# One merged norm, eight gelu buffers and shares spread by DMA in a fused token, attention and expert kernel

## The chip, the cores and the metric

The kernel runs on one core of a Trainium2 chip. The metric is the device time of one execution in microseconds; the median of 3 runs of the kernel before is 560.4 us (559.72 to 561.01).

## What is computed

2048 tokens with 64 features pass four stages, each added to a running sum h: a tree of small embeddings per token, four layers of linear attention with a feed-forward part, 30 iterations of a small gated map, a decoder attention with decays, and at last a mixture of eight experts, of which each token uses two. Every stage gets a norm of h. The end, which the change touches, is this:

```python
h = h + _L1_ffn_ref(_layernorm(h, axis=-1), gamma, beta, Wr, br, W1, b1, W2, b2)

def _layernorm(x, axis=-1, eps=1e-05):
    m = jnp.mean(x, axis=axis, keepdims=True)
    v = jnp.var(x, axis=axis, keepdims=True)
    return (x - m) / jnp.sqrt(v + eps)

def _L1_ffn_ref(x, gamma, beta, Wr, br, W1, b1, W2, b2):   # E = 8, K = 2, D = 64, H = 128
    mu = jnp.mean(x, axis=-1, keepdims=True)
    var = jnp.mean(jnp.square(x - mu), axis=-1, keepdims=True)
    xn = (x - mu) * jax.lax.rsqrt(var + EPS) * gamma + beta
    logits = jnp.einsum('bsd,de->bse', xn, Wr) + br
    top_vals, top_idx = jax.lax.top_k(logits, K)
    w = jax.nn.softmax(top_vals, axis=-1)
    w_full = jnp.einsum('bsk,bske->bse', w, jax.nn.one_hot(top_idx, E, dtype=w.dtype))
    y = jnp.zeros(x.shape[:-1] + (DOUT,), x.dtype)
    for e in range(E):
        h = jax.nn.gelu(jnp.einsum('bsd,dh->bsh', xn, W1[e]) + b1[e], approximate=False)
        y_e = jnp.einsum('bsh,hd->bsd', h, W2[e]) + b2[e]
        y = y + y_e * w_full[..., e, None]
    return y
```

So two norms stand in a row ahead of the experts, the second with gamma and beta. All experts are computed for all tokens, and each result is multiplied by the token's share, which is zero for six of the eight.

## The kernel before

**Layout.** Features lie on the partitions: the first 1024 tokens on partitions 0 to 63, the second 1024 on 64 to 127 (`HALVES`), so that a tile is 128 x 1024, worked in two chunks of 512 columns (`NCH`, `CH`). Each engine has its own instruction list, in the order written by hand; engines wait for each other by semaphores, and nothing is reordered. f32 matmuls run as two instructions each in the profile.

**A norm** (`ln` in the blocks of TensorE, ScalarE and VectorE, L605 to L618, L919 to L933, L1185 to L1196): per chunk a matmul with a centring matrix, Square on ScalarE, a matmul with an averaging matrix, Ln and Exp on ScalarE (this gives rstd), then the product with rstd on VectorE and, where there are gamma and beta, a multiply-add. Norm `N9 + 2` writes x, norm `N9 + 3` reads it and writes xn with gamma and beta (L821, L822, L1032, L1033, L1367 to L1370).

**Routing** (L823 to L826, L1371 to L1413): eight small matmuls give the logits of 16 tiles of 128 tokens with tokens on the partitions; VectorE adds the bias, takes the largest eight and their indices tile by tile, forms the two picks, and with Exp of the gap from ScalarE the share of each expert. The shares are split into three bf16 parts, turned by eight TensorE transposes (48 rows), copied out to `share_T`, and then a matmul per (expert, chunk) with a 0/1 matrix `pick_b` spreads one expert's row over the 64 partitions of each half (L848). `pick_b` is a bf16 copy of the constant `pick_expert`, made at L1170 during the tree stage.

**The expert loop.** v = 0 to 15 counts (expert, chunk). Per v there are two up matmuls (`up(u)`, one for each half, K = 64, output into bank u % 4), two gelus on ScalarE into `act_h` (four buffers, L1041), two down matmuls (one for each half, 64 output partitions, both into bank 4 + v % 2, L856), the spreading matmul into bank 6 + v % 2 and its copy by ScalarE to `share_w` (L1046). VectorE adds the bias and multiplies with the share (L1418) and adds the result to `hres` (L1422). TensorE's order per v is: spreading matmul, ups of v + 1, downs of v. Ups 0 to 3 come ahead of the transposes. Down v waits for the add of v - 2, which frees its bank; gelu waits for the down that frees its buffer. At the end `hres` is turned (L863), copied out by ScalarE (L1049) and stored by SP (L481).

**Queues.** SP issues the loads of the start, the id tables of the tree stage through a DRAM table `id_dram` (L462, L468), the weights of each attention layer, and then nothing until the final store. Constants are loaded on ScalarE's queue at the start (L873).

## Time and profile before

| | |
|---|---|
| median of 3 runs | 560.4 us |
| the profiled execution | 560.25 us |
| its span, first to last instruction | 558.4 us |
| TensorE busy | 470.8 us, 84% |
| VectorE busy | 343.4 us, 61% |
| ScalarE busy | 349.0 us, 62% |
| GpSimd busy | 151.0 us, 27% |
| mean granted TensorE clock | 0.942 of full |
| DMA moved | 13.74 MB, nearly all before 70 us |

Times in the profile are microseconds from the first instruction. PE is TensorE's matmul, PEld its weight load, DVE VectorE, ACT ScalarE, POOL GpSimd, SP the sync engine. Matmuls are pipelined and their ends are modelled, so distances between starts tell more than durations. The span is 1.85 us shorter than the execution's time; what lies around it is the same for both kernels' sums.

### The profile page before, as it was taken

The numbers are of one execution on the slowest core, as the hardware profiler recorded it, in microseconds if no ns is written. First come the engines' busy times: TensorE is split into PE (matmuls) and PEld (weight loads), VectorE is DVE, ScalarE is ACT, GpSimd is POOL, SyncE is SP. The second block draws the span as 40 slices with busy tenths as digits, with TensorE's granted clock in tenths as the row PEclk, the third lists the DMA queues.
The fourth block names the chain that finished last, engine by engine and source line by source line (L and its number), as shares of the span: only waits on it lengthen the run. The fifth ranks groups of instructions, "written<-read, shape, count | busy, mean of one in ns | idle before, by whom it ended". The sixth has DMA issues, their size and how long they took to land.

```text
span 558.4 us, 9420 instructions
## 1 busy us (share of the span) xinstructions
PE 470.8 (84%) x2716; PEld 288.9 (52%) x2719; DVE 343.4 (61%) x906; ACT 349.0 (62%) x925; POOL 151.0 (27%) x153
## 2 busy tenths in 40 slices
PE   2299967778789789886999999999999899966995
PEld 1143313342442534523988888888888455522221
DVE  2357642472642724624889898989898387436564
ACT  1035652447536464475999999999999463053774
POOL 5600303200000000000677777777777000000000
PEclk9999995899969989698999999999999899996998
DMA  7566100000000000000000000000000000000001
GB/s 266 129 201 200 47 0 1 0 2 16 14 17 14 0 17 14 0 0 0 1 0 0 0 0 0 0 0 0 0 0 0 1 2 1 1 0 1 1 1 38
DMA packets 12337, 13.74 MB, mean 25 GB/s; under 512 B 2913, under 2 KB 11937, under 8 KB 12065
## 3 DMA queue, kind: packets, MB, share of 16 engines
q1 hardware_dynamic: 11664, 11.79, 7.1%
q10 hardware_dynamic: 144, 1.62, 0.8%
q0 software_dynamic: 512, 0.13, 0.3%
q8 instruction: 9, 0.15, 0.1%
q14 instruction: 8, 0.06, 0.0%
HBM read 12.95 MB, written 0.59 MB: 24 GB/s over the span
## 4 chain that ended last, share of the span: by engine, by line
issue 43%; PE 27%; POOL 18%; DVE 5%; ACT 3%; DMA 3%; POOLq 1%; SPq 0%; ACTq 0%
PE ps L514 26%; POOL f_rstd_sb L508 17%; POOL wide L500 1%; DMA wt<-weights 1%; DMA space<-id_dram 1%; ACT squares L892 1%; ACT logs L897 1%; POOLq L507 1%; ACT logs L925 0%; ACT rstd L927 0%; POOLq L505 0%; DVE top_i L1380 0%; DVE space L1061 0%; DVE act_h L1058 0%; DVE norm_tmp L1064 0%
## 5 line engine op out<-in xcount | busy, mean ns | idle before, releaser
L508 POOL TENSOR_TENSOR f_rstd_sb<-f_sumsq,minus_half 128x4 f32<-128x4 f32 x120 | 120.9, 1007 | 211.2 <-DVE f_sumsq L1296 211.2
L514 PE MATMUL ps<-ct,space 128*128 128x128 f32 x480 | 90.7, 312 | 3.9 <-ACT space L985 1.3
L1064 DVE SCALAR_TENSOR_TENSOR space<-ps,f_c_gain,space 128x128 f32<-128x128 f32 x240 | 73.1, 346 | 17.7 <-ACT space L975 10.8
L514 PEld LDWEIGHTS ps<-ct,space 128*128 128x128 f32 x480 | 67.7, 191 | 16.4 <-ACT space L985 9.6
L514 PE MATMUL ps<-f_w,space 128*128 128x128 f32 x480 | 74.4, 278 | 0.0
L985 ACT ACTIVATE space<-space 128x128 f32<-128x128 f32 x240 | 67.9, 309 | 2.8 <-DVE space L1064 0.4
L514 PEld LDWEIGHTS ps<-f_w,space 128*128 128x128 f32 x480 | 64.3, 195 | 0.0
L980 ACT ACTIVATE f_squares<-ps 128x128 f32<-128x128 f32 x240 | 61.6, 278 | 2.0 <-PE ps L514 1.5
L975 ACT ACTIVATE space<-ps,f_c 128x256 f32<-128x256 f32 x120 | 55.5, 462 | 3.8 <-PE ps L514 1.2
L727 PE MATMUL ps<-ct,space 128*128 128x128 f32 x240 | 52.2, 299 | 1.2 <-DVE space L1058 1.2
L1296 DVE TENSOR_REDUCE f_sumsq<-f_squares 128x4 f32<-128x260 f32 x120 | 49.7, 414 | 2.0 <-ACT f_squares L980 2.0
L514 PE MATMUL ps<-squares,ct 128*128 128x512 f32 x80 | 44.6, 659 | 7.5 <-ACT squares L892 3.9
L1058 DVE TENSOR_TENSOR space<-ps,f_rstd_sb 128x256 f32<-128x256 f32 x120 | 49.8, 415 | 0.8 <-POOL f_rstd_sb L508 0.8
L921 ACT ACTIVATE squares<-ps 128x512 f32<-128x512 f32 x26 | 15.5, 595 | 40.3 <-PE ps L514 40.3
L1058 DVE TENSOR_TENSOR norm_tmp<-ps,rstd 128x512 f32<-128x512 f32 x22 | 15.2, 691 | 41.3 <-ACT rstd L927 41.3
L514 PEld LDWEIGHTS ps<-squares,ct 128*128 128x128 f32 x80 | 13.5, 202 | 34.2 <-ACT squares L921 20.6
L514 PE MATMUL ps<-x,ct 128*128 128x512 f32 x40 | 23.6, 697 | 5.1 <-DVE x L1058 4.6
L1058 DVE TENSOR_TENSOR act_h<-ps,decay 128x512 f32<-128x512 f32 x32 | 21.3, 685 | 9.5 <-PE ps L514 9.5
L925 ACT ACTIVATE logs<-ps,eps_col 128x512 f32<-128x512 f32 x26 | 17.7, 681 | 14.8 <-PE ps L514 14.8
L514 PE MATMUL ps<-hn,lb 64*128 64x512 f32 x64 | 20.4, 683 | 7.6 <-DVE hn L1061 7.6
L727 PEld LDWEIGHTS ps<-ct,space 128*128 128x128 f32 x240 | 24.5, 141 | 4.3 <-DVE space L1058 1.6
L1064 DVE SCALAR_TENSOR_TENSOR x<-ps,lb,x 128x512 f32<-128x512 f32 x8 | 6.0, 751 | 32.8 <-PE ps L514 32.8
(234 smaller groups left out, 715.7 us busy)
## 6 DMA issues: line engine op xcount, KB each, us to landing
space<-id_dram SPq DMA_DIRECT2D x5, 768.0 KB, 6.3
wide<-id_dram SPq DMA_DIRECT2D x3, 768.0 KB, 10.5
ct<-consts ACTq DMA_DIRECT2D x1, 1578.0 KB, 6.9
wt<-weights SPq DMA_DIRECT2D x1, 1150.0 KB, 9.5
la<-layer_a SPq DMA_DIRECT2D x4, 225.5 KB, 2.5
lb<-layer_b SPq DMA_DIRECT2D x4, 194.5 KB, 2.5
space<-id_dram SPq DMA_DIRECT2D x3, 256.0 KB, 4.3
wide<-id_dram SPq DMA_DIRECT2D x3, 256.0 KB, 4.5
```

Of the source, the lines that this page charges most:

```text
L500: nc.gpsimd.memset(wide[:, :], 0.0).then_inc(pool_zeroed, 1)
L508: nc.gpsimd.tensor_tensor(f_rstd_sb[:, g, :], f_sumsq[:, g, :], minus_half[:, :], ALU.pow).then_inc(f_rstd, 1)
L514: return nc.tensor.matmul(o, l, r, start=start, stop=stop, **kw)
L727: last = nc.tensor.transpose(state_ps(g)[:, k * P:(k + 1) * P], half_group(f_tok, g, k), C("ident"))
L921: A_(chunk(squares, c), bank(c), ACT.Square).then_inc(ln_squared, 1)
L925: order.did(A_(chunk(logs, c), bank(2 + c), ACT.Ln, bias=eps_col[:, 0:1]))
L975: A_(group(f_tanh, t), state_ps(t), ACT.Tanh, bias=f_c[:, 0:1], scale=1.0 / NORM_GAIN).then_inc(f_tanh_ready, 1)
L980: A_(f_squares[:, 4 * g + 2 * k:4 * g + 2 * k + 2, 0:D], centred(k).rearrange("p (h d) -> p h d", h=HALVES), ACT.Square).then_inc(f_square ...
L985: A_(half_group(f_gate, t, k), half_group(f_mid, t, k), ACT.Silu, scale=1.0 / NORM_GAIN).then_inc(f_gate_ready, 1)
L1058: return V.tensor_tensor(o, a, b, op)
L1064: return V.scalar_tensor_tensor(out=o, in0=a, scalar=s, in1=b, op0=op0, op1=op1)
L1296: V.tensor_reduce(f_sumsq[:, g, :], f_squares[:, 4 * g:4 * g + 4, :], AX.X, ALU.add).then_inc(f_summed, 1)
```

## The change

Three things change, all but one in the stage of the experts.

- The norm ahead of the experts is computed once. With v the variance of h, the norm of the norm has rstd (v(1 + eps) + eps^2)^-0.5, so Ln gets scale 1 + eps and bias eps^2 (`eps_sq_col`), and the second norm's instructions are gone on TensorE, ScalarE and VectorE.
- `moe_h` has eight gelu buffers (`act_h` and four chunks of `space`). TensorE's order becomes: ups 0 to 5, down 0, ups 6 and 7, down 1, then the transposes, then per v from 2 on: down v, ups of v + 2.
- The shares aren't split. Eight f32 transposes (16 rows) go to banks 6 and 7, ScalarE and VectorE copy one chunk each to `share_T` (f32). For expert 0 two f32 matmuls with `pick_first` spread the shares and ScalarE copies them. For experts 1 to 7 SP stores the 16 x 1024 table to `share_dram` and reads it back with 14 transfers, one per expert and half, each of one 4 KB row to 64 partitions, into `wide`, which is free by then; VectorE waits for both of an expert's transfers. ScalarE's copies and the matmuls of these experts are gone.

The constant `pick_expert` (1024 columns) becomes `pick_first` (128), and the cast to `pick_b` and the memset of `share_T` go.

```diff
--- before.py
+++ after.py
@@ -59,7 +59,7 @@
     ("head_mask", HEADS), ("diff", P), ("causal", P), ("pos_row", P), ("pos_left", 1),
-    ("vocab", 3), ("pick_expert", E * P), ("iota_e", E),
+    ("vocab", 3), ("pick_first", P), ("iota_e", E),
 ]
@@ -130,6 +130,7 @@
         eps_col = sb("eps_col", [P, 1])
+        eps_sq_col = sb("eps_sq_col", [P, 1])
         ids_T = sb("ids_T", [P, COLS], BF16)
@@ -215,7 +216,6 @@
         dv_tok = view(4, D)
-        pick_b = sb("pick_b", [P, E * P], BF16)
         slope_neg = sb("slope_neg", [P, 1])
@@ -245,11 +245,11 @@
         share = sb("share", [P, NT, E])
-        share_rest = sb("share_rest", [P, NB, HALVES * E])
-        share_parts = sb("share_parts", [P, NB, 3, HALVES * E], BF16)
-        share_T = view(1).bitcast(BF16)[:, 0:COLS]
+        share_T = view(1)
         share_w = view(2, CH)
         y_part = view(3, CH)
+        share_wide = [chunk(wide[:, k * COLS:(k + 1) * COLS], c) for k in range(E - 1) for c in range(NCH)]
+        moe_h = [act_h[:, k, :] for k in range(4)] + [chunk(space[:, k, :], c) for k in (5, 6) for c in range(NCH)]
         out_tok = view(4, P)
@@ -344,6 +344,8 @@
         share_T_ready = sem("share_T_ready")
+        share_row_out = sem("share_row_out")
+        share_in = [sem("share_in_%d" % e) for e in range(1, E)]
         share_w_ps = sem("share_w_ps")
@@ -395,6 +397,7 @@
+        share_dram = nc.dram_tensor("share_dram", (HALVES, E, COLS), F32).ap()
         id_dram = nc.dram_tensor("id_dram", (HALVES, SLOTS, COLS), BF16).ap()
@@ -476,6 +479,13 @@
                 sp.dma_start(lb[:, :], layer_b[i]).then_inc(layer_b_in, 16)
+            sp.wait_ge(share_T_ready, NCH)
+            sp.dma_start(share_dram.rearrange("h e t -> (h e) t"), share_T[0:HALVES * E, :]).then_inc(share_row_out, 16)
+            sp.wait_ge(share_row_out, 16)
+            for e in range(1, E):
+                for half in range(HALVES):
+                    sp.dma_start(wide[half * D:(half + 1) * D, (e - 1) * COLS:e * COLS], share_dram[half, e, :].partition_broadcast(D)) \
+                        .then_inc(share_in[e - 1], 16)
             sp.wait_ge(final_tok, NCH)
@@ -819,7 +829,6 @@
             ln(N9 + 2, hres)
-            ln(N9 + 3)
             pe.wait_ge(hn_ready, (2 * LAYERS + 2) * NCH)
@@ -833,30 +842,36 @@
-            for u in range(4):
-                up(u)
-            pe.wait_ge(share_ready, 1)
-            for j in range(NB):
-                last = nc.tensor.transpose(ps[:, 5, :].bitcast(BF16)[0:3 * 2 * E, j * P:(j + 1) * P],
-                                           share_parts[:, j, :, :].rearrange("p k e -> p (k e)"), ident_b[:, :])
-            last.then_inc(share_turned, 1)
-            pe.wait_ge(share_T_ready, 2)
-            for v in range(E * NCH):
-                e, c = v // NCH, v % NCH
-                if v >= 2:
-                    pe.wait_ge(share_w_ready, v - 1)
-                mm(bank(6 + v % 2), pick_b[:, e * P:(e + 1) * P], chunk(share_T, c)).then_inc(share_w_ps, 1)
-                for u in (2 * v + 2, 2 * v + 3):
-                    if 4 <= u < len(units):
-                        up(u)
+            def down(v):
+                e = v // NCH
                 if v >= 2:
...
                     last = mm(ps[half * D:(half + 1) * D, 4 + v % 2, :], W("moe_w2")[:, e * D:(e + 1) * D],
-                              act_h[:, (2 * v + half) % 4, :])
+                              moe_h[(2 * v + half) % 8])
                 last.then_inc(m_down, 1)
+
+            for u in range(6):
+                up(u)
+            down(0)
+            for u in range(6, 8):
+                up(u)
+            down(1)
+            pe.wait_ge(share_ready, 1)
+            for j in range(NB):
+                last = nc.tensor.transpose(ps[0:HALVES * E, 6 + j // 4, (j % 4) * P:(j % 4 + 1) * P],
+                                           share[:, 2 * j:2 * j + 2, :].rearrange("p h e -> p (h e)"), C("ident"))
+            last.then_inc(share_turned, 1)
+            pe.wait_ge(share_T_ready, NCH)
+            for c in range(NCH):
+                mm(bank(6 + c), C("pick_first")[0:HALVES * E, :], chunk(share_T, c)[0:HALVES * E, :]).then_inc(share_w_ps, 1)
+            for v in range(2, E * NCH):
+                down(v)
+                for u in (2 * v + 4, 2 * v + 5):
+                    if u < len(units):
+                        up(u)
             for c in range(NCH):
@@ -920,17 +935,19 @@
-            def ln_root(n, c):
+            def ln_root(n, c, twice=False):
+
                 act.wait_ge(ln_var, n * NCH + (c + 1))
-                order.did(A_(chunk(logs, c), bank(2 + c), ACT.Ln, bias=eps_col[:, 0:1]))
+                order.did(A_(chunk(logs, c), bank(2 + c), ACT.Ln, bias=(eps_sq_col if twice else eps_col)[:, 0:1],
+                             scale=1.0 + EPS if twice else 1.0))
                 order.wait()
...
-            def ln(n):
+            def ln(n, twice=False):
                 for c in range(NCH):
...
                 for c in range(NCH):
-                    ln_root(n, c)
+                    ln_root(n, c, twice)
@@ -1029,21 +1046,21 @@
-            ln(3 + 2 * LAYERS)
-            ln(4 + 2 * LAYERS)
+            ln(3 + 2 * LAYERS, twice=True)
             act.wait_ge(gap_ready, 1)
...
                 act.wait_ge(m_up, u + 1)
-                if u >= 4 and u % 2 == 0:
-                    act.wait_ge(m_down, v - 1)
-                A_(act_h[:, u % 4, :], bank(u % 4), ACT.Gelu, bias=W("moe_b1")[:, e:e + 1]).then_inc(m_gelu, 1)
-                if u % 2 == 1:
-                    act.wait_ge(share_w_ps, v + 1)
-                    if v >= 2:
-                        act.wait_ge(m_added, v - 1)
-                    A_(share_w[:, v % 2, :], bank(6 + v % 2), ACT.Copy).then_inc(share_w_ready, 1)
+                if u >= 8 and u % 2 == 0:
+                    act.wait_ge(m_down, v - 3)
+                A_(moe_h[u % 8], bank(u % 4), ACT.Gelu, bias=W("moe_b1")[:, e:e + 1]).then_inc(m_gelu, 1)
+                if u == 7:
+                    act.wait_ge(share_turned, 1)
+                    A_(chunk(share_T, 0)[0:HALVES * E, :], bank(6)[0:HALVES * E, :], ACT.Copy).then_inc(share_T_ready, 1)
+                    for c in range(NCH):
+                        act.wait_ge(share_w_ps, c + 1)
+                        A_(share_w[:, c, :], bank(6 + c), ACT.Copy).then_inc(share_w_ready, 1)
             for c in range(NCH):
@@ -1064,6 +1081,7 @@
             order.did(V.memset(eps_col[:, :], EPS))
+            order.did(V.memset(eps_sq_col[:, :], EPS * EPS))
             dve.wait_ge(weights_in, 16)
@@ -1167,7 +1185,6 @@
                     TS(heads_neg[:, :], W("slope_heads"), -1.0, None, ALU.mult, ALU.bypass).then_inc(slopes_ready, 1)
-                    V.tensor_copy(pick_b[:, :], C("pick_expert")).then_inc(slopes_ready, 1)
             normal(N_UNITS - 1)
@@ -1365,9 +1382,7 @@
             for c in range(NCH):
-                ln(N9 + 2, c, x, ln_in)
-            for c in range(NCH):
-                ln(N9 + 3, c, xn, hn_ready, gamma=W("moe_gamma"), beta=W("moe_beta"))
+                ln(N9 + 2, c, xn, hn_ready, gamma=W("moe_gamma"), beta=W("moe_beta"))
             dve.wait_ge(logits_ps, 1)
@@ -1394,28 +1409,19 @@
             order.wait()
-            order.did(TT(share[:, :, :], share_1[:, :, :], share_2[:, :, :], ALU.add))
-
-            order.wait()
-            whole = share[:, :, :].rearrange("p (j h) e -> p j (h e)", h=HALVES)
-            rest = share_rest[:, :, :]
-            order.did(V.tensor_copy(share_parts[:, :, 0, :], whole))
-            order.wait()
-            order.did(TT(rest, whole, share_parts[:, :, 0, :], ALU.subtract))
-            order.wait()
-            order.did(V.tensor_copy(share_parts[:, :, 1, :], rest))
-            order.wait()
-            TT(share_parts[:, :, 2, :], rest, share_parts[:, :, 1, :], ALU.subtract).then_inc(share_ready, 1)
-
-            V.memset(share_T[:, :], 0.0).then_inc(share_T_ready, 1)
+            TT(share[:, :, :], share_1[:, :, :], share_2[:, :, :], ALU.add).then_inc(share_ready, 1)
             dve.wait_ge(share_turned, 1)
-            dve.wait_ge(share_T_ready, 1)
-            V.tensor_copy(share_T[0:3 * 2 * E, :], ps[:, 5, :].bitcast(BF16)[0:3 * 2 * E, :]).then_inc(share_T_ready, 1)
+            V.tensor_copy(chunk(share_T, 1)[0:HALVES * E, :], bank(7)[0:HALVES * E, :]).then_inc(share_T_ready, 1)
             for v in range(E * NCH):
...
                 dve.wait_ge(m_down, v + 1)
-                dve.wait_ge(share_w_ready, v + 1)
-                order.did(STT(y_part[:, v % 2, :], bank(4 + v % 2), W("moe_b2")[:, e:e + 1], share_w[:, v % 2, :], ALU.add, ALU.mult))
+                if e == 0:
+                    dve.wait_ge(share_w_ready, v + 1)
+                    gate = share_w[:, c, :]
+                else:
+                    dve.wait_ge(share_in[e - 1], 16 * HALVES)
+                    gate = share_wide[v - NCH]
+                order.did(STT(y_part[:, v % 2, :], bank(4 + v % 2), W("moe_b2")[:, e:e + 1], gate, ALU.add, ALU.mult))
                 order.wait()
@@ -1470,8 +1476,7 @@
-    c["pick_expert"] = np.concatenate([(p[:, None] % E == e) & (p[:, None] // E % HALVES == p[None, :] // D)
-                                       & (p[:, None] < 3 * HALVES * E) for e in range(E)], 1)
+    c["pick_first"] = (p[:, None] == p[None, :] // D * E)
     c["iota_e"] = np.broadcast_to(np.arange(E)[None, :], (P, E))
...

```

## Rows read from the trace of the kernel before

**Rows 1.** Chain that ended last, expert stage: start us, us, what.

```profile
513.77 14.59 PE ps L514 x49
```

**Rows 2.** Timeline, one expert step: start us, us, engine, line, operation.

```profile
537.85 0.39 PE L514 MATMUL ps<-space,pick_b 128*128 128x512 bf16 x1
...
537.96 0.75 DVE L1064 SCALAR_TENSOR_TENSOR space<-ps,wt,space 128x512 f32<-128x512 f32 x1 [0.91 <-PE ps L514]
...
538.17 1.13 PE L514 MATMUL ps<-space,wt 64*128 64x512 f32 x4
...
538.27 0.60 ACT L1046 ACTIVATE space<-ps 128x512 f32<-128x512 f32 x1
...
538.75 0.69 DVE L1058 TENSOR_TENSOR hres<-hres,space 128x512 f32<-128x512 f32 x1
...
539.23 1.08 PE L514 MATMUL ps<-act_h,wt 128*64 128x512 f32 x4
...
539.33 1.27 ACT L1041 ACTIVATE act_h<-ps,wt 128x512 f32<-128x512 f32 x2 [0.46 <-PE ps L514]
...
540.24 0.39 PE L514 MATMUL ps<-space,pick_b 128*128 128x512 bf16 x1
```

**Rows 3.** Timeline of the two norms, same columns.

```profile
493.93 0.69 DVE L1058 TENSOR_TENSOR x<-ps,rstd 128x512 f32<-128x512 f32 x1 [3.55 <-ACT rstd L927]
...
496.88 1.98 PE L514 MATMUL ps<-squares,ct 128*128 128x512 f32 x4
...
499.32 0.69 DVE L1058 TENSOR_TENSOR norm_tmp<-ps,rstd 128x512 f32<-128x512 f32 x1 [3.46 <-ACT rstd L927]
...
501.88 2.06 PEld L514 LDWEIGHTS ps<-wt,space 128*128 128x128 f32 x16 [3.86 <-DVE space L1061]
```

**Rows 4.** Timeline, routing, and the start of down 14.

```profile
503.98 3.42 PE L514 MATMUL ps<-space,wt 64*128 64x512 f32 x8
...
507.38 1.27 ACT L1041 ACTIVATE act_h<-ps,wt 128x512 f32<-128x512 f32 x2
...
509.88 0.29 DVE L1058 TENSOR_TENSOR share<-share 128x128 f32<-128x128 f32 x1
...
512.49 0.68 DVE L1413 COPY space<-ps 48x1024 bf16<-48x1024 bf16 x1 [0.60 <-PE ps L840]
...
548.78 0.20 PEld L514 LDWEIGHTS ps<-act_h,wt 128*64 128x64 f32 x4 [0.76 <-issue]
```

**Rows 5.** Busy by engine, granted clock, DMA share and rate, 502 to 513 us.

```profile
502.00:513.00 11.00, 6.45 (x32) 3.92 (x32) 7.85 (x65) 2.77 (x4) 0.00 (x0) 0.72 0.00 1
```

**Rows 6.** Timeline, the last transposes.

```profile
552.95 0.66 PE L863 MATMUL ps<-ct,hres 128*128 128x128 f32 x4 [0.84 <-DVE hres L1058]
```

**Rows 7.** DMA issues: tile, queue, count, KB each, us to landing.

```profile
space<-id_dram SPq DMA_DIRECT2D x5, 768.0 KB, 6.3
...
ct<-consts ACTq DMA_DIRECT2D x1, 1578.0 KB, 6.9
...
space<-id_dram SPq DMA_DIRECT2D x3, 256.0 KB, 4.3
...
id_dram<-ids_T SPq DMA_DIRECT2D x2, 32.0 KB, 1.5
```

**Rows 8.** Timeline of the start: eighth gather, VectorE taking the ids.

```profile
13.19 0.94 POOL L490 DMA_INDIRECT ids<-id_table,idx  x1 [0.30 <-issue]
...
16.85 0.22 DVE L1112 CAST ids_b<-ids 128x128 bf16<-128x128 int32 x1
```

**Rows 9.** Timeline, VectorE behind the cast of pick_b.

```profile
54.38 0.75 DVE L1064 SCALAR_TENSOR_TENSOR norm_tmp<-ps,tree_bias,rstd 128x512 f32<-128x512 f32 x1 [1.22 <-ACT rstd L901]
```

**Rows 10.** Timeline of ScalarE, first key Exp of attention layers 2, 3, 4.

```profile
149.19 0.69 ACT L942 ACTIVATE space<-ps,k_neg 128x512 f32<-128x512 f32 x1 [4.62 <-DVE k_neg L1061]
...
187.18 0.69 ACT L942 ACTIVATE space<-ps,k_neg 128x512 f32<-128x512 f32 x1 [4.62 <-DVE k_neg L1061]
...
223.98 0.69 ACT L942 ACTIVATE space<-ps,k_neg 128x512 f32<-128x512 f32 x1 [4.62 <-DVE k_neg L1061]
```

## The prediction

> **What bounds the kernel now.** I read the chain of work that ended last first, because it says which engine holds the end. From 513.77 us on it is one run of TensorE pieces [rows 1]; the reader is to see that no other engine stands between them. Next comes the timeline of one step of the expert loop, that is one (expert, column chunk) pair, v of 16 [rows 2]. Two starts of the bf16 spreading matmul lie 540.24 - 537.85 = 2.39 us apart: 0.32 us to the up pair, 1.06 to the down pair, 1.01 to the next spreading matmul. In the same 2.39 us ScalarE works 1.27 + 0.60 us and VectorE 0.75 + 0.69 us, so both wait for TensorE: a bound by TensorE's issue, 16 steps long. Ahead of it, 489 to 513 us, nothing is bound by an engine's rate; there the engines hand one tile to the next, and the timeline is read for what ends each wait [rows 3, 4]. The granted clock averages 0.72 from 502 to 513 us [rows 5], between the full 2.4 GHz and half of it, after idle stretches of TensorE: the eight instructions of the first four ups take 3.42 us [rows 4] where four take 1.13 at full clock [rows 2].
>
> **One norm for two.** The second norm repeats the first, stage for stage: first product with rstd at 493.93, its twin at 499.32, 5.39 us later [rows 3]. The merged norm keeps the first one's matmuls and roots (same Ln and Exp shapes, another scale and bias) and takes the second one's tail: product, gamma and beta, twice, 499.32 to the router's first weight load at 501.88. So the router starts at 493.93 + 2.56 = 496.49: a gain of 5.39 us, all on the path, since nothing else runs there.
>
> **Tail of the routing.** The last sum of the shares ends at 509.88 + 0.29 = 510.17 now, so at 504.78. The three-way bf16 split behind it (four instructions) and the memset go; that would bring the transposes forward, but it isn't what ends last any more. TensorE now has work queued ahead of them: ups 4 to 7 and downs 0 and 1. ScalarE's first gelu moves from 507.38 to 501.99 [rows 4], at 0.635 us each: gelu 0 done 502.6, gelu 1 503.3, gelu 3 504.5. Up 4 waits for gelu 0, up 5 for gelu 1 (503.3; some 0.9 long, an estimate just under half of the 1.98 us of [rows 3]; to 504.2), down 0 to 505.2, ups 6 and 7 to 506.3, down 1 to 507.3, by the pairs of [rows 2]. Then eight f32 transposes, of which four take 0.66 us [rows 6], some 1.2: 508.5. The copy out, split over two engines, takes about 0.68 by the wider one now [rows 4]. Call its end T = 509.2. This is later than shares alone would allow, but 8 ups and 2 downs are then behind.
>
> **From T to the steady loop.** The first spreading matmul, now f32, costs half of a 1.98 us four-instruction group [rows 3], 1.0; copy 0.60, product 0.75, add 0.69 [rows 2], so add 0 ends at T + 3.15 and down 2, which needs its bank, starts at T + 3.2. Add 1 ends at T + 4.6. Down 2, ups 8 and 9, down 3, ups 10 and 11 bring TensorE to T + 7.3. In the meantime SP stores the table of shares and reads it back. SP has nothing else queued but the final store, which waits for work after 550 us. A 32 KB store lands in 1.5 us; 64 KB I take at 1.7 (bounds 1.5 and 3.0). Expert 1 needs two transfers of 256 KB. One alone lands in 4.3, one of 768 KB in 6.3 [rows 7]; both together, 512 KB, 5.2 to 5.3. So expert 1's shares stand at T + 7.1 (bounds 5.5, if the 256 KB figure holds for the pair, and 8.5, if the pair lands only at the 6.3 us of the 768 KB one). VectorE waits for them from T + 4.6, in order, with everything behind it; add 2 ends at T + 8.55 and down 4 starts at T + 8.6, 1.3 us later than TensorE could. The later tables: 512 KB per expert, by the slope of [rows 7] (512 KB in 2.0 us) far inside the 4.1 us that an expert takes. So the DMA shows once, at expert 1.
>
> The Trainium skill, page "SBUF — State Buffer", section "Door 1: The DMA port swizzle", says that a transfer to 64 partitions reaches half of the ports and measured 196 GB/s at 1 MiB; by it 512 KB take an estimated 2.7 us. No transfer of the trace goes to 64 partitions. By that rule expert 1 stands some 0.7 us later and the sum is 0.7 us more; seven experts would need 19 us, still ahead of use.
>
> **The loop.** Without the spreading matmul a step is 2.39 - 0.32 = 2.07 us on TensorE. ScalarE (1.27) and VectorE (1.44) stay below, and eight gelu buffers put the gelus two steps ahead of their use; they are worth nothing in the steady loop, since gelus didn't bind there before either. Bounds of the step: if the change from ups to downs cost nothing, each pair would take what one full f32 matmul of 512 columns takes, about 0.86 (two of them 1.98 with the tail of the last [rows 3]), so 1.7 in all; 2.39 if something other than the spreading matmul fills its 0.32. I take 2.07, since the two pairs' own distances are read directly; at 1.7 the sum would be 3.7 us less, which is the low end of my range. Down 14 then starts at T + 8.6 + 10 x 2.07 = T + 29.3 = 538.5; now it starts at 548.78 [rows 4]. From there to the end nothing changes. Gain 10.3 us, the norm's 5.39 included.
>
> **The start.** The constants shrink from 1578 KB by 448 KB (896 columns). They land 6.9 us after issue [rows 7], so 448/1578 of 6.9 us, 2.0, is the upper end. But behind it stands the gather of ids: the eighth is issued at 13.19 and VectorE takes the ids at 16.85 without idling [rows 8], so between nothing and a few tenths can come through. I take 0.3 (bounds 0 and 2.0). The cast of the spreading table ran on VectorE ahead of an idle 1.22 us [rows 9]; its removal is hidden by that and worth nothing. One memset of a column at the start: nothing.
>
> **The sum.** The profiled run took 560.25 us (span 558.4), within 0.2 of the median of the runs, 560.4, so it is used as it is: 560.25 - 10.3 - 0.3 = 549.6 us.
>
> **Rivals.**
> 1. The clock. Idle stretches of TensorE are followed by stretches at half clock [rows 5]. If picks, downs 2 and 3 and their ups run so, they take 7.1 instead of 4.1 us and down 4 starts up to 2.6 us later; a shift of the start can also move half-clock stretches in the attention layers, where equal layers took 187.18 - 149.19 = 38.0 and 223.98 - 187.18 = 36.8 us [rows 10]. With the 2.6 us, which already stand beyond the wait for the DMA, 552.2. Against it: TensorE has ups and downs to do where it now idles behind the first four ups. The other way round, a layer regains 1.2 and the start 1: 547.4.
> 2. Issue paces the loop: the step stays at 2.39. Ten steps at 0.32 more: 552.8. Against it: instructions go too, not only columns.
> 3. The transfers serialize at their full landing time, the side where the change loses: 14 x 4.3 = 60 us after the store, expert 7 at 571 instead of 550, some 581 us in all. It decides once an expert's 512 KB take over 5.6 us (94 GB/s: store landed at 511, last table needed at 549.9 for no gain). For it: every pair must be finished before its expert, and each half is a transfer of its own. Against it: 768 KB cost only 2 us more than 256 [rows 7]. The Trainium skill, page "DMA: Bandwidth & Descriptors", section "Rules for kernel authors", says that two transfers to disjoint partition halves serialize on the same engines and advises one transfer over 128 partitions; no row shows such a pair, and only a price well above that of the bytes would make it this rival.
> 4. The change doesn't do what it says: the transfers aren't ready and the restart stays late enough to give back all: 560.
>
> **Chances.** Forecast 0.62 (its own range 547.8 to 551.5); rival 1 slow side 0.16, fast side 0.07; rival 2 0.08; rival 3 0.05; rival 4 0.02. The range is 546.0 to 554.5: it takes in rivals 1 and 2 and the bounds of the DMA term. A measurement of this kernel can tell about 0.2% from no change. Faster 0.93, same 0.02, slower 0.05.
>
> **What would show it.** The router's first weight load 2.56 us behind the first product with rstd, at about 496, and only one norm's instructions ahead of it. Transposes right behind down 1; VectorE idle some 2.5 us before the product of v = 2, released by a DMA, and never again; starts of up pairs 2.07 us apart after that at clock 1.00; ScalarE idle about 0.8 us a step; the out tail unchanged. Wrong would be: idle time before products of later experts with a DMA as its end (rival 3), steps of 2.39 (rival 2), a clock of 0.5 behind T (rival 1).

## The result and the profile after

The changed kernel takes 550.5 us in the median (549.5 to 551.2) beside 560.1 for the kernel before on the same chip, a ratio of 0.983 with a 95% interval of 0.980 to 0.985. The forecast was 549.6. The profiled execution took 550.54 us with a span of 548.7, the same 1.85 us around it, so its timeline can be laid beside the sum.

For all that follows I cut the span in two at the first matmul of the norm ahead of the experts. What lies ahead of it I call the front, the rest the stage. Before, the stage begins at 489.57 [rows 3] and lasts 558.4 - 489.57 = 68.8 us. After, it begins at 488.36 and lasts 60.3: of the gain 8.5 us lie in the stage and 1.2 in the front. The sum had 10.3 and 0.3.

Timeline of the changed kernel, from the norm to the start of the steady loop. The columns are start, duration, engine and line, output and inputs, count, and in brackets the idle time ahead with what ended it. Answers to [rows 3, 4].

```profile
488.36 1.99 PE L524 MATMUL ps<-hres,ct 128*128 128x512 f32 x4
...
492.72 0.69 DVE L1075 TENSOR_TENSOR norm_tmp<-ps,rstd 128x512 f32<-128x512 f32 x1 [3.56 <-ACT rstd L944]
...
495.29 3.29 PE L524 MATMUL ps<-wt,space 128*128 128x16 f32 x16 [3.13 <-DVE space L1078]
...
504.42 0.29 DVE L1075 TENSOR_TENSOR share<-share 128x128 f32<-128x128 f32 x1
...
507.35 1.04 PE L864 MATMUL ps<-ct,share 128*16 128x128 f32 x8
...
508.43 0.68 DVE L1414 COPY space<-ps 16x512 f32<-16x512 f32 x1 [3.72 <-PE ps L864]
...
509.14 0.33 SPq L483 DMA_DIRECT2D share_dram<-space  x1
...
511.06 8.80 SPq L487 DMA_DIRECT2D wide<-share_dram  x14
...
512.55 5.86 PE L524 MATMUL ps<-space,wt 128*64 128x512 f32 x16 [1.41 <-DVE hres L1075]
...
516.09 0.75 DVE L1081 SCALAR_TENSOR_TENSOR space<-ps,wt,wide 128x512 f32<-128x512 f32 x1 [2.20 <-DMA wide<-share_dram]
516.87 0.69 DVE L1075 TENSOR_TENSOR hres<-hres,space 128x512 f32<-128x512 f32 x1
...
518.34 1.08 PE L524 MATMUL ps<-act_h,wt 128*64 128x512 f32 x4
...
520.41 1.08 PE L524 MATMUL ps<-act_h,wt 128*64 128x512 f32 x4
...
541.65 0.75 DVE L1081 SCALAR_TENSOR_TENSOR space<-ps,wt,wide 128x512 f32<-128x512 f32 x1
```

The reader is to see four things. The router begins 2.57 us behind the first product with rstd, as the sum had it, but its 16 instructions (x16) take 3.29 us. The transposes begin at 507.35, right behind down 1, 2.6 us after the shares. VectorE waits 2.20 us for the first table, and yet down 4, at 518.34, does not wait for VectorE: the add of v = 2 ends at 516.87 + 0.69 = 517.56, 0.8 us ahead. TensorE is busy until then with the group at 512.55, two downs and two up pairs, 5.86 us long. And the downs follow at 520.41 - 518.34 = 2.07 us.

The chain that ended last has one TensorE piece from that group on (start, length, what it made, count), where the chain of before goes on in more pieces [rows 1]:

```profile
512.55 26.59 PE ps L524 x96
```

Windows of the changed kernel (window, its length, busy time of PE, PEld, DVE, ACT and POOL, granted clock, DMA share, GB/s). The router runs at half clock, 1.2 GHz, and so does a good part of the group of downs 2 and 3; the full 2.4 GHz comes back during 516. The transfers move 225 to 238 GB/s at a DMA share (the number ahead of it) of 1.

```profile
496.00:497.00 1.00, 1.00 (x7) 1.00 (x6) 0.00 (x0) 0.00 (x0) 0.00 (x0) 0.50 0.00 0
...
514.00:515.00 1.00, 1.00 (x4) 0.51 (x4) 0.00 (x0) 0.00 (x0) 0.00 (x0) 0.50 1.06 238
...
517.00:518.00 1.00, 1.00 (x6) 0.30 (x4) 1.00 (x2) 0.64 (x2) 0.00 (x0) 1.00 1.00 225
```

DMA issues of the changed kernel (KB each, then median us from issue to landing), against [rows 7]:

```profile
wide<-share_dram SPq DMA_DIRECT2D x14, 256.0 KB, 7.2
...
ct<-consts ACTq DMA_DIRECT2D x1, 1130.0 KB, 5.4
...
share_dram<-space SPq DMA_DIRECT2D x1, 64.0 KB, 1.9
```

### The profile page after: what moved, and what is told of

Same layout as the page of the kernel before. It is cut to its first block, busy times and chain, and to the rows that moved or that the text cites. A ratio compares the mean times of both kernels' runs of the same rounds, so it can differ in the third digit from the quotient of the medians.

```text
span 548.7 us, 9355 instructions
## 1 busy us (share of the span) xinstructions
PE 466.5 (85%) x2699; PEld 288.1 (53%) x2699; DVE 340.7 (62%) x899; ACT 337.0 (61%) x906; POOL 151.2 (28%) x153
## 4 chain that ended last, share of the span: by engine, by line
issue 44%; PE 26%; POOL 19%; DVE 4%; ACT 3%; DMA 2%; POOLq 1%; SPq 0%; ACTq 0%; DVEq 0%
PE ps L524 25%; POOL f_rstd_sb L518 17%; POOL wide L510 1%; DMA space<-id_dram 1%; DMA wt<-weights 1%; ACT squares L907 1%; ACT logs L912 1%; POOLq L517 1%; POOLq L515 0%; DVE hres L1075 0%; DVE space L1078 0%; DVE act_h L1075 0%; DVE space L1081 0%; DMA id_dram<-ids_T 0%; DVE norm_tmp L1081 0%
## 5 line engine op out<-in xcount | busy, mean ns | idle before, releaser
L524 PE MATMUL ps<-squares,ct 128*128 128x512 f32 x76 | 42.9, 665 | 7.4 <-ACT squares L907 3.8
L936 ACT ACTIVATE squares<-ps 128x512 f32<-128x512 f32 x24 | 14.3, 595 | 38.8 <-PE ps L524 38.8
L524 PE MATMUL ps<-space,wt 64*128 64x512 f32 (+2 forms) x100 | 31.8, 704 | 2.2 <-DVE hres L1075 1.4
L1081 DVE SCALAR_TENSOR_TENSOR norm_tmp<-ps,tree_bias,rstd 128x512 f32<-128x512 f32 x14 | 10.5, 750 | 23.1 <-ACT rstd L916 23.1
```

Of the source, the lines that this page charges most:

```text
L524: return nc.tensor.matmul(o, l, r, start=start, stop=stop, **kw)
L936: A_(chunk(squares, c), bank(c), ACT.Square).then_inc(ln_squared, 1)
L1081: return V.scalar_tensor_tensor(out=o, in0=a, scalar=s, in1=b, op0=op0, op1=op1)
```

## The experiments

Each kernel is the changed one with one edit, unless its diff says otherwise. The ratio is always against the kernel before on the same chip. Front and stage come from each kernel's profiled execution and the span.

| kernel | median us | before beside | ratio (95%) | front us | stage us |
|---|---|---|---|---|---|
| before | 560.1 | | | 489.6 | 68.8 |
| changed | 550.5 | 560.1 | 0.983 (0.980 to 0.985) | 488.4 | 60.3 |
| a_norm_only | 556.4 | 559.3 | 0.995 (0.992 to 0.998) | 487.2 | 65.2 |
| b_wide_consts | 551.2 | 559.3 | 0.987 (0.981 to 0.992) | 486.8 | 60.9 |
| c_four_bufs | 550.4 | 559.3 | 0.985 (0.979 to 0.990) | 483.6 | 60.4 |
| d_bf16_back | 554.0 | 559.3 | 0.992 (0.989 to 0.994) | 483.3 | 65.4 |
| g_early_turn | 547.2 | 559.6 | 0.979 (0.971 to 0.988) | 487.8 | 57.3 |
| e_warm_router | 551.0 | 559.6 | 0.986 (0.977 to 0.994) | 488.4 | 60.9 |
| i_no_table_1 | 548.4 | 559.6 | 0.982 (0.975 to 0.990) | 489.7 | 60.3 |
| j_128_rows | 549.4 | 559.6 | 0.985 (0.975 to 0.995) | 487.4 | 59.0 |
| l_two_norms | 556.3 | 559.9 | 0.993 (0.990 to 0.996) | 489.9 | 65.7 |
| f_warm_restart | 551.6 | 559.9 | 0.983 (0.977 to 0.989) | 489.9 | 59.8 |
| m_changed_again | 550.8 | 559.9 | 0.984 (0.981 to 0.988) | 489.8 | 60.3 |
| n_early_again | 545.1 | 559.9 | 0.975 (0.971 to 0.980) | 486.4 | 58.9 |

How to read it: the front is nearly the same code in every row and yet ends anywhere from 483.3 to 489.9 us, more than most edits are worth. The stage of the changed kernel repeats to 0.04 us (60.34 and 60.30). So the edits to the stage are judged by the stage, and the medians show whether the whole agrees. Even the stage is one execution, though: g_early_turn and n_early_again are the same kernel, and their stages are 57.3 and 58.9. A difference of stages counts here only where rows show the place that it comes from. The medians are of 4 to 10 executions, for j_128_rows of two.

### One part alone: the norm

```diff
@@ before.py @@
             ln(N9 + 2, hres)
-            ln(N9 + 3)
...
-            ln(3 + 2 * LAYERS)
-            ln(4 + 2 * LAYERS)
+            ln(3 + 2 * LAYERS, twice=True)
```

> The kernel before with the merged norm alone. My theory: the second norm's 5.39 us were all on the path, but the earlier start of the router puts its eight logits matmuls into half clock, as in the changed kernel (3.29 instead of 2.17 us), so the time falls by 4.3 to 5.4 us, to about 555.2. Rival: the clock is a matter of where a stretch falls and not of the idle time ahead, then the whole 5.4 come through (554.7) and the logits take 2.1 to 2.2 us. The start is as before, the centring matmul of the norm at 489.6.

Measured: the stage shrinks from 68.8 to 65.2, by 3.7, not by 5.39. The router's row of this kernel says where a part of it went:

```profile
487.23 1.99 PE L515 MATMUL ps<-hres,ct 128*128 128x512 f32 x4
...
494.16 3.35 PE L515 MATMUL ps<-wt,space 128*128 128x16 f32 x16 [3.12 <-DVE space L1061]
```

It starts where it should, 6.93 us behind the norm's first matmul, as in the changed kernel (495.29 - 488.36), and runs at half the rate. The logits stand 10.3 us after the norm's start against 14.5 before: 4.2 gained, 1.2 given back to the clock. Another 0.5 goes behind them, in the first up pair of the loop: it takes 2.03 us here and 1.57 before, because more of it falls into half clock. So the rival is out, and the theory's 4.3 to 5.4 was too much: the stage gives 3.7, the medians 2.9.

### One part undone: the norm, with the rest as changed

```diff
             ln(N9 + 2, hres)
+            ln(N9 + 3)
...
-            ln(3 + 2 * LAYERS, twice=True)
+            ln(3 + 2 * LAYERS)
+            ln(4 + 2 * LAYERS)
```

> The changed kernel with the two norms of before. My theory: the norm is worth 5.39 us less up to 1.3 where the merged one sends the router into half clock; the stage takes 64.6 to 65.7 us. Rival: part of the norm's gain depends on the new order behind it, then less than 64.

Measured: stage 65.7, 5.4 us over the changed kernel, the whole 556.3. The router runs at full clock again, but the group at the restart of the downs is longer:

```profile
502.20 2.11 PE L524 MATMUL ps<-wt,space 128*128 128x16 f32 x16 [3.03 <-DVE space L1080]
...
518.30 7.04 PE L524 MATMUL ps<-space,wt 128*64 128x512 f32 x16 [1.41 <-DVE hres L1077]
```

1.2 us are won at the router (2.11 against 3.29) and 1.2 lost at the restart (7.04 against 5.86). The norm is worth its 5.4; where the half clock falls changes with it, and here the two cancel. Beside the changed kernel on the same chip (m_changed_again, 550.8) the medians say 5.5.

### One part undone: the constants' size

```diff
-    ("vocab", 3), ("pick_first", P), ("iota_e", E),
+    ("vocab", 3), ("pick_first", P), ("iota_e", E), ("unused", (E - 1) * P),
```

> The changed kernel with 896 unused columns put back into the constants. My theory after the traces: the smaller constants are worth 1.2 us, since weights landed and the first matmul ran that much earlier (8.35 to 7.14), so this kernel takes about 551.7, and the first matmul starts at 8.35. Rival, my prediction's step: 0.3 us, because the gather of ids ends it; then 550.8, with VectorE idle ahead of its cast of ids.

First matmul of this kernel, and then of the changed one:

```profile
8.49 1.65 PE L524 MATMUL ps<-ct,wt 128*128 128x128 f32 x6 [8.49 <-DMA wt<-weights]
```

```profile
7.14 1.65 PE L524 MATMUL ps<-ct,wt 128*128 128x128 f32 x6 [7.14 <-DMA wt<-weights]
```

The three kernels with wide constants begin at 8.32 to 8.49, the others at 7.14 to 8.19. So the smaller load brings the first matmul forward, by 0.8 us from mean to mean. The chips differ in this; on one chip a_norm_only and b_wide_consts begin at 8.32 and 8.49, c_four_bufs and d_bf16_back at 7.49 and 7.30, 1.0 us apart. The rival's sign, VectorE idle ahead of its cast of ids, isn't there. The time moved by 0.7 us (551.2 against 550.5), less than the intervals. The profiled execution (549.5, the shortest of the four) has a stage that is 0.5 us longer than the changed kernel's: the store of the shares landed in 3.4 us here, not 1.9, and down 4 idled 0.58 us for the add behind the late table. Its front is 1.5 us shorter, although it began 1.35 us later. So what the size is worth in the end can't be told from the medians, and between theory and rival they do not decide.

### One part undone: the gelu buffers

```diff
-                              moe_h[(2 * v + half) % 8])
+                              moe_h[(2 * v + half) % 4])
...
-                if u >= 8 and u % 2 == 0:
-                    act.wait_ge(m_down, v - 3)
-                A_(moe_h[u % 8]
+                if u >= 4 and u % 2 == 0:
+                    act.wait_ge(m_down, v - 1)
+                A_(moe_h[u % 4]
```

> The changed kernel with four gelu buffers in place of eight, order of work as it is. My theory: in the steady loop the four added buffers are worth nothing (step 2.07 either way); at the restart ScalarE's gelus of v = 2 and 3 move behind downs 0 and 1 and stay hidden, so the same time, 550.5, to 0.5 us more. Rival: gelu of a pair then waits for the down two steps before and the down waits for the gelu, so that the loop gets a step of 2.3 to 2.4 and the time 553 to 555.

Measured: stage 60.40 against 60.34, step 2.07. With this order of ups and downs the additional buffers are worth nothing.

### The spreading matmul put back into each step

```diff
             for v in range(2, E * NCH):
+                if v >= 4:
+                    mm(bank(6), ident_b[:, :], ct[:, 256:512].bitcast(BF16))
                 down(v)
```

> The changed kernel with a bf16 matmul of 512 columns put back into each step from v = 4 on, as the spreading matmul was, its result unused. My theory: TensorE's issue is the bound, the step returns from 2.07 to 2.39 us, 12 x 0.32 = 3.8 us more, 554.3. Rival: part of the gain per step came from ScalarE's copy or from waits that are gone, then the step stays below 2.3 and the time below 553.3.

TensorE's timeline, one step:

```profile
524.37 0.39 PE L524 MATMUL ps<-ct,ident_b 128*128 128x512 bf16 x1
524.69 1.08 PE L524 MATMUL ps<-act_h,wt 128*64 128x512 f32 x4
525.70 1.13 PE L524 MATMUL ps<-space,wt 64*128 64x512 f32 x4
526.76 0.39 PE L524 MATMUL ps<-ct,ident_b 128*128 128x512 bf16 x1
```

526.76 - 524.37 = 2.39, the step of before [rows 2]. Twelve such steps should add 12 x 0.32 = 3.8; the stage grew by 5.0. Of the 5.0 the restart group is 1.3 again, 7.12 us here against 5.86, and the router 0.3, 3.60 against 3.29. The steps make the other 3.4 and not 3.8, because in the changed kernel down 15 idles 0.43 us for its gelu, and here the matmul put back stands in that time. The whole: 554.0, 3.5 above the changed kernel. The matmul that is gone accounts for the step, and ScalarE's copy, which is not put back here, for nothing of it.

### Is the wait for the first table hidden?

```diff
-                if e == 0:
-                    dve.wait_ge(share_w_ready, v + 1)
+                if e <= 1:
+                    dve.wait_ge(share_w_ready, c + 1)
```

> The changed kernel in which expert 1 takes the spread shares of expert 0 and so waits for no table; that part of the result is not the reference's. All transfers stay. My theory: the 2.20 us that VectorE waits for expert 1's table are hidden, because TensorE reaches down 4 only 0.8 us after the add that they delay, being at half clock: the product of v = 2 comes 2.2 us earlier, the product of v = 4 and the stage (60.34) move by 0 to 0.3. Rival, the prediction's step: the wait ends last and costs 0.8 to 1.3 us, stage 59.0 to 59.5.

The products of v = 2 and v = 4:

```profile
515.64 0.75 DVE L1081 SCALAR_TENSOR_TENSOR space<-ps,wt,space 128x512 f32<-128x512 f32 x1 [0.43 <-PE ps L524]
...
520.73 0.75 DVE L1081 SCALAR_TENSOR_TENSOR space<-ps,wt,wide 128x512 f32<-128x512 f32 x1 [0.59 <-PE ps L524]
```

Reckoned from the norm's start (489.74), v = 2 comes 25.90 us after it, 1.8 earlier than in the changed kernel (516.09 - 488.36 = 27.73). Two steps on only 0.1 us is left of this (30.99 against 31.11), and the stage is 60.26 against 60.34. The theory held. The wait was there, and it was hidden behind TensorE's half clock.

### The clock at the router and at the restart

Matmuls whose output nobody reads, put into TensorE's idle time: ahead of the router (e), and about the spreading matmuls (f).

```diff
@@ e_warm_router @@
             ln(N9 + 2, hres)
+            for _ in range(3):
+                mm(bank(6), C("mean"), chunk(squares, 0))
             pe.wait_ge(hn_ready
@@ f_warm_restart @@
             last.then_inc(share_turned, 1)
+            pe.wait_ge(m_gelu, 8)
+            mm(bank(0), C("mean"), chunk(squares, 0))
             pe.wait_ge(share_T_ready, NCH)
...
+            mm(bank(0), C("mean"), chunk(squares, 0))
+            mm(bank(0)[:, 0:256], C("mean"), squares[:, 0:256])
             for v in range(2, E * NCH):
                 down(v)
```

> The changed kernel with three f32 matmuls of 512 columns, their result unused, on TensorE while it waits for the norm's product and gamma. My theory: the idle 3.1 us there put the router into half clock; with them the eight logits matmuls take 2.2 instead of 3.29 us, logits stand 9.2 instead of 10.25 us after the norm's start, and the stage takes 59.2 us instead of 60.34 if the clock holds later on as before. Rival: the clock falls for another reason (the router's narrow matmuls themselves), then the logits still take 3.2 us and the stage stays at 60.3 to 60.8.

```profile
495.37 1.96 PE L524 MATMUL ps<-wt,space 128*128 128x16 f32 x16 [0.55 <-DVE space L1080]
...
501.39 1.99 PE L524 MATMUL ps<-space,wt 64*128 64x512 f32 x4 [2.15 <-ACT act_h L1059]
503.32 1.98 PE L524 MATMUL ps<-act_h,wt 128*64 128x512 f32 x4
```

A miss. The router ran at full clock (1.96 us) and the logits came 1.3 us earlier, but then the clock fell to a half from 502.7 to 506.1, where it had been full, so that down 0 took 1.98 instead of 1.08, and again at the restart. What stands ahead of this fall is the 2.15 us that TensorE idled for the first gelus. Moreover the store landed in 3.0 us. The stage came out 0.5 longer, the whole at 551.0. What ran ahead of the router moved the fall; it didn't take it away.

> The changed kernel with f32 matmuls, their results unused, in TensorE's idle 0.77 and 1.41 us ahead of and behind the spreading matmuls of expert 0. My theory: idle time and the 16-row spreading matmuls let the clock fall there; with full-height matmuls it holds, down 2 to up 11 take 4.2 instead of 5.8 us, but then VectorE's wait for expert 1's table (2.2 us) is what ends last, so that the stage gains 0.6 to 0.9 of the 1.6 us and takes 59.5. Rival: the clock falls all the same, stage 60.4 to 61.

```profile
514.23 4.21 PE L524 MATMUL ps<-space,wt 128*64 128x512 f32 x16
...
519.29 1.08 PE L524 MATMUL ps<-act_h,wt 128*64 128x512 f32 x4 [0.85 <-DVE hres L1079]
```

Here the clock held, and the group took 4.21 us instead of 5.86. And at once the other limit shows: down 4 idles 0.85 us for the add on `hres`, which waited for the table. The stage gained 0.6 us of the 1.65. Clock and DMA lie beside each other at this place, and the one that is late hides the other. (The whole, 551.6, doesn't show the gain: the front was 489.9.)

### One transfer to 128 partitions instead of two to 64

```diff
-                for half in range(HALVES):
-                    sp.dma_start(wide[half * D:(half + 1) * D, (e - 1) * COLS:e * COLS], share_dram[half, e, :].partition_broadcast(D)) \
-                        .then_inc(share_in[e - 1], 16)
+                sp.dma_start(wide[:, (e - 1) * COLS:e * COLS], share_dram[0, e, :].partition_broadcast(P)) \
+                    .then_inc(share_in[e - 1], 16)
...
-                    dve.wait_ge(share_in[e - 1], 16 * HALVES)
+                    dve.wait_ge(share_in[e - 1], 16)
```

> The changed kernel with seven transfers of 512 KB, each the row of the first half spread over all 128 partitions, in place of fourteen of 256 KB to 64 partitions; the second half's shares are then not the reference's. In the changed kernel the stream runs at 225 to 240 GB/s for some 15.5 us. My theory: reaching only 64 partitions sets that rate, so it rises to 330 GB/s or more, the stream takes 10 to 11 us and expert 1's table lands about 1 us earlier; the stage stays at 60.0 to 60.4. Rival: reading one row again and again sets the rate, it stays near 235 GB/s and the table lands as before.

Windows while the transfers run:

```profile
514.00:515.00 1.00, 1.00 (x7) 0.19 (x5) 0.10 (x1) 0.91 (x2) 0.00 (x0) 1.00 1.00 397
...
518.00:519.00 1.00, 1.00 (x6) 0.20 (x4) 0.66 (x1) 0.78 (x2) 0.00 (x0) 1.00 1.04 426
```

The same bytes at 397 and 426 GB/s instead of 225 to 238: the rate nearly doubles with all 128 partitions. The rival is out, since each row is still read again and again. But the edit also makes each transfer twice as large and halves their number, so the part of the partitions alone isn't separated. Product v = 2 follows the first product in 3.87 us instead of 5.07. And it buys nothing: from the first product to the end 37.64 us pass against 37.68. The stage is 1.4 shorter for another reason, the router at full clock:

```profile
494.35 1.96 PE L523 MATMUL ps<-wt,space 128*128 128x16 f32 x16 [3.13 <-DVE space L1077]
```

Nothing was added ahead of it, and the idle time is the 3.13 us that stood ahead of 3.29 us of router in the changed kernel. The clock fell here too, but during 496, when the router was done, and ups 0 to 3 took 3.43 us. So the stage missed its 60.0 to 60.4, for a reason that has nothing to do with the edit.

### The transposes earlier

TensorE turns the shares right behind down 0, and ups 6 and 7 and down 1 come while the copies run.

```diff
             down(0)
-            for u in range(6, 8):
-                up(u)
-            down(1)
             pe.wait_ge(share_ready, 1)
...
             last.then_inc(share_turned, 1)
+            for u in range(6, 8):
+                up(u)
             pe.wait_ge(share_T_ready, NCH)
             for c in range(NCH):
                 mm(bank(6 + c), C("pick_first")[0:HALVES * E, :], ...
+            down(1)
```

> The changed kernel with the transposes ahead of ups 6 and 7 and down 1, and down 1 behind the two spreading matmuls. The stage from the norm's first matmul to the end takes 60.34 us in the changed kernel. My theory: shares stand 2.6 us before the transposes there, so the turn, the table and the first product come 1.7 to 2 us earlier, and down 1 fills TensorE's idle time at the restart: stage 58.6, first product at 20.8 instead of 22.66 us from the norm. Rival: the restart is bound by the half clock, and the stage stays at 60.0 to 60.4 though the first product comes earlier.

TensorE's timeline:

```profile
503.74 1.08 PE L524 MATMUL ps<-act_h,wt 128*64 128x512 f32 x4
504.75 1.04 PE L861 MATMUL ps<-ct,share 128*16 128x128 f32 x8
...
506.78 1.98 PE L524 MATMUL ps<-space,ct 16*128 16x512 f32 x4
508.69 1.08 PE L524 MATMUL ps<-act_h,wt 128*64 128x512 f32 x4
510.27 4.21 PE L524 MATMUL ps<-space,wt 128*64 128x512 f32 x16 [0.50 <-DVE hres L1076]
514.61 1.08 PE L524 MATMUL ps<-act_h,wt 128*64 128x512 f32 x4
```

The spreading matmuls come 506.78 - 487.75 = 19.0 us behind the norm's start instead of 20.8, the idle time ahead of down 2 is 0.50 instead of 1.41, and the group runs at full clock. The stage is 57.3: 3.1 less. The rival is out; the theory's 58.6 was the 1.8 us of the earlier turn alone, and the clock that held at the restart (4.21 us against 5.86) came on top. Once more, beside the changed kernel on one chip, six runs of each:

> The changed kernel as it is, for a comparison on the same chip. My theory: stage from the norm's first matmul to the end 60.3 us, median 9 to 10 us under the kernel before. Rival: the gain lies in where half-clock stretches of the attention layers fall, then the stage keeps 60.3 but the medians differ by 6 or less, or 12 or more.

> The kernel with the early transposes once more, beside the changed kernel. My theory: the order gives 1.7 us and the clock that holds at the restart 1.4 more, stage 57.3 us, and the median 3 us under the changed kernel's. Rival: the full clock at the restart was chance; then the stage is 58.5 to 59 with half clock behind the spreading matmuls.

Changed 550.8 (550.0 to 551.9), early transposes 545.1 (544.0 to 549.9). The changed kernel is 9.1 us under the kernel before, as its theory had it. The second is faster than the first by 5.7 us, where 3 were expected. Only a part of this is the edit's. Its stage is 58.9, not 57.3, and so only 1.4 shorter than the changed kernel's this time, because the store landed in 3.2 us and down 4 had to wait for the table:

```profile
share_dram<-space SPq DMA_DIRECT2D x1, 64.0 KB, 3.2
```

```profile
509.04 4.21 PE L524 MATMUL ps<-space,wt 128*64 128x512 f32 x16 [0.50 <-DVE hres L1076]
...
514.98 1.08 PE L524 MATMUL ps<-act_h,wt 128*64 128x512 f32 x4 [1.73 <-DVE hres L1076]
```

The rival's number fits this stage, but not its reason: the clock held at the restart once more. Another 3.4 us of the two profiled executions lie in the front, where not one instruction differs: the granted clock in the attention layers (225 to 262 us) is 0.91 here and 0.86 in the changed kernel of the same chip. Why the clock fell less there isn't settled. What the edit itself is worth is 1.4 to 3.1 us by the stages of two profiles; that part of it which is the clock at the restart was seen in both, and no more than that is shown.

## Why the prediction was right, point by point

Forecast 549.6, measured 550.5, and the profile shows what was right in the sum and what only came out so. The stage was to gain 10.3 us and gained 8.5; the front was to gain 0.3 and gained 1.2. Half of what the stage fell short by came back at a place that had been put at nearly nothing, and this is luck.

- **The norm, 5.39 us.** Right as it was read: the router starts 2.57 us behind the first product, where 2.56 was forecast, and l_two_norms puts the norm at 5.4. Missing was that the 16 short matmuls behind the idle time run at half clock: 3.29 instead of 2.11 us. Shown in the changed kernel and in a_norm_only, while in j_128_rows the router kept the full clock; in the profiled run it made 1.1 us against the 2.17 us before. This is the mechanism of the first rival, at a place that it had not named.
- **The tail of the routing.** The transposes were forecast behind down 1 and T, the end of the copy, at 509.2. It ended at 508.43 + 0.68 = 509.11. But this is two errors that cancel: 1.2 us early from the front, 1.1 us late from the router.
- **The table.** The product of v = 2 at T + 7.1 was forecast and it stands at T + 6.98; the rows of other transfers gave the price well. The store took 1.9, not 1.7. The step "down 4 starts at T + 8.6, 1.3 us later than TensorE could" failed: down 4 starts at T + 9.23, and what it waits for is TensorE itself, 5.86 us for two downs and two up pairs that take 4.21 at full clock. The 1.3 us of DMA were there and hidden (i_no_table_1: worth 0.1), and the clock cost 0.6 more than they. That was again the first rival, by the sign that it had been given, a clock of 0.5 behind T, with a smaller price than its 2.6: the group is 5.86 - 4.21 = 1.65 us over its length at full clock. With the clock held the forecast's picture appears: in f_warm_restart and n_early_again down 4 idles for the table.
- **The half-ports rule.** The Trainium skill, page "SBUF — State Buffer", section "Door 1: The DMA port swizzle", gives 64 partitions half of the ports. The runs agree in the direction: 225 to 238 GB/s to 64 partitions, 397 and 426 to 128, though there with half as many transfers of twice the size. The rate to 64 is above the page's 196 GB/s at 1 MiB. The 0.7 us that I worked out from it did not show, since T + 6.98 came without them. Serializing (third rival) stayed away: 14 transfers were through in some 16 us, and no later product waited. (In b_wide_consts and c_four_bufs the product of v = 4 waited too, 0.53 and 0.47 us, and no down came later by it.)
- **The step, 2.07 us.** Exact, and d_bf16_back brings 2.39 back. The second rival is out. Down 14 was forecast at 538.5 and came at 539.02.
- **The buffers, nothing.** Right (c_four_bufs, 0.06 us).
- **The start, 0.3 us.** The mis-sized term: the norm began 1.2 us earlier. The first matmul came forward by 8.35 - 7.14 = 1.2 and kept it. The step that failed is the one behind it: I had taken the chain through the gather of ids [rows 8] for the one that binds and let nearly nothing through. That VectorE takes the ids without idling means that they lay ready. What the cast of the ids follows is VectorE's work behind the first matmul: it comes 8.50 us after that matmul before, at 16.85, and 8.56 after, at 15.70. In b_wide_consts and c_four_bufs the eighth gather is issued at 13.28 and 13.23, the same time, and the casts come at 17.18 and 16.02, behind first matmuls at 8.49 and 7.49. How much of the 1.2 reaches the end stays open: from the first matmul to the norm it is 481.22 us both before and after, but 475.95 to 482.34 in the other kernels, so that the two are equal is partly luck as well.

The sum of the three: -0.9 (start) + 1.1 (router) + 0.6 (restart) = +0.8, 549.6 + 0.8 = 550.4, and 550.54 was measured. The right number came partly from terms that cancel. What each part gave fits this: the norm's 5.4 (l_two_norms) and the steps' 3.4 (d_bf16_back) are 8.8 of a stage gain of 8.5. By this estimate from single profiles the new order at the restart and the shares by DMA gave nothing of their own beyond the matmul that they spare.

## What to carry to other kernels

When a stage of short steps handed from engine to engine loses one of them, price what remains at both clock levels: an idle stretch of TensorE of 1.4 or 3.1 us here was followed by 1.1 to 1.7 us of loss at half clock, though not in every kernel. A wait that the trace shows, released by a DMA, is worth only what the next engine isn't late by anyway; take it away alone (i_no_table_1) before paying for a faster transfer (j_128_rows). And ask what can run while a small result travels: the transposes in front of two ups and a down, instead of behind them, were worth more than the DMA's rate.

## What the runs showed of the hardware that was not expected

- The same idle time ahead of the router, 3.12 to 3.13 us, was followed by a router at half clock in all but one of the kernels with one norm and nothing added ahead of the router (3.18 to 3.60 us) and by one at full clock in j_128_rows (1.96). With two norms, before and in l_two_norms, it was 3.03 us, and the router took 2.17 and 2.11. In j_128_rows and these two the clock fell too, but only at the end of the router or behind it, so the idle time alone doesn't say when. Added matmuls ahead of it moved the fall to 502.7 (e); added ones about the spreading matmuls (f) and the earlier transposes (g, n) held it at the restart.
- The front, the same work, ended at 483.3 to 489.9 us in single executions. Medians of whole runs can't resolve an edit of 1 us in this kernel; the stage can, to 0.04 us in the two profiles of the changed kernel, where the clock falls and the store lands alike.
- A 64 KB store to DRAM landed in 1.9 us in nine profiles and in 3.0 to 3.4 in three (b, e, n), and with it moved everything behind the table.
